# Products of ones on TensorE ahead of waits at both ends of a two-layer graph transformer

## What was changed

`ones16` is a constant tile of 128 x 128 ones. A new helper multiplies it by itself, repeated to 512 columns, into a bank whose content nobody needs at that point. It is called with 53 products before the first step, with 10 at step 2 ahead of the first attention of layer 0, and with 10, 10, 22, 12 and 30 in the last steps: ahead of the last pair's output projection, of its keys and queries in layer 1, of the last product of the pair before it, of its attention in layer 1, and of its last product. In the last steps the helper waits first for the last pair's sums of layer 0 (`o0_added`), which releases the bank.

```diff
+                def keep_clock(b, count):
+                    for _ in range(count):
+                        nc.tensor.matmul(bank[b][:], ones16[:], ones16[:].unsqueeze(1).broadcast_to([P, BANK // P, P]),
+                                         start=True, stop=True)
+
+                def keep_clock_last(count):
+                    pe.wait_ge(S["o0_added"], 2 * PAIRS)
+                    keep_clock(PE_BANKS[slot_of["o0_1"]][1], count)
...
+                    if n - 4 == PAIRS - 1:
+                        keep_clock_last(10)
                     if live(n - 4):
                         queries_keys_1(n - 4, "k1", wk1)
                         queries_keys_1(n - 4, "q1", wq1)
+                    if n == 2:
+                        pe.wait_ge(S["v0_lo"], 2)
+                        keep_clock(PE_BANKS[slot_of["v0_1"]][1], 10)
                     if live(n - 2):
                         attend_0(n - 2, 0)
...
+                    if n - 5 == PAIRS - 1:
+                        keep_clock_last(12)
                     if live(n - 5):
                         attend_1(n - 5, 0)
...
+                    if n - 2 == PAIRS - 1:
+                        keep_clock_last(10)
                     if live(n - 2):
                         output_projection(n - 2)
...
+                    if n - 5 in (PAIRS - 2, PAIRS - 1):
+                        keep_clock_last(22 if n - 5 == PAIRS - 2 else 30)
                     if live(n - 5):
                         last_product(n - 5)
...
                 pe.wait_ge(s_const, CONSTANTS)
+                keep_clock(PE_BANKS[slot_of["o0_1"]][1], 53)
                 pipeline(steps)
```

## The program it belongs to

```python
# layer 0, 8 heads of 32
attn = softmax(q @ k.T / sqrt(32))
for r in range(4):
    out += (attn * (adj == r)) @ (src @ Wv[r] + bv[r])
x = ln(src + out @ Wo + bo)
x = ln(x + gelu(x @ W1 + b1) @ W2 + b2)
# layer 1, 8 heads of 32
e = leaky_relu(q1 @ k1.T, 0.2)
h = softmax(where(adj > 0, e, -9e15)) @ v1
y = ln(concat([ln(h), x]) @ Wffn.T)
return y + x
```

## Baseline

| | before |
|---|---|
| median of 3 runs | 2367.92 us (2364.23 to 2368.27) |
| span of the profiled execution | 2366.3 us |
| PE busy | 2258.9 us (95%) |
| ACT busy | 2133.7 us (90%) |
| DVE busy | 2052.4 us (87%) |
| POOL busy | 2009.3 us (85%) |
| granted TensorE clock, 20 to 30 us | 0.93 |
| granted TensorE clock, 50 to 60 us | 0.50 |
| granted TensorE clock, 200 to 240 us | 1.00 |
| granted TensorE clock, 2310 to 2340 us | 0.67 |
| granted TensorE clock, 2340 to 2360 us | 0.50 |

### Its profile

One profiled execution on the slowest core, in us unless ns is written; L12 is line 12 of the kernel. 1 busy time (PEld: TensorE's weight loads), 2 busy tenths in 40 slices (PEclk: granted clock), 3 DMA queues, 4 the chain that ended last, 5 costly groups with the idle time before them and its releaser, 6 DMA issues.

```text
span 2366.3 us, 82433 instructions
## 1 busy us (share of the span) xinstructions
PE 2258.9 (95%) x30016; PEld 1832.0 (77%) x30016; DVE 2052.4 (87%) x5578; ACT 2133.7 (90%) x6027; POOL 2009.3 (85%) x2135
## 2 busy tenths in 40 slices
PE   3799999999999999999999999999999999999983
PEld 2578888878878878887887887887888888788762
DVE  3679999999999999999999999999999999899862
ACT  4689999999999999999999999999999999999962
POOL 5779888888988988988888898898888888898863
PEclk8999999999999999999999999999999999999996
DMA  7447667676776776767767777677676767767643
GB/s 166 83 80 126 124 120 125 117 127 122 124 128 114 127 125 117 122 122 125 123 118 130 114 125 131 112 128 124 118 122 122 127 122 115 130 117 120 117 77 63
DMA packets 950390, 280.97 MB, mean 119 GB/s; under 512 B 879073, under 2 KB 949473, under 8 KB 949986
## 3 DMA queue, kind: packets, MB, share of 16 engines
q1 hardware_dynamic: 946816, 273.32, 66.1%
q10 hardware_dynamic: 3170, 2.37, 0.4%
HBM read 40.12 MB, written 16.78 MB: 24 GB/s over the span
## 4 chain that ended last, share of the span: by engine, by line
PE 73%; POOL 9%; ACT 6%; DMA 5%; issue 4%; DVE 2%; SPq 1%; ACTq 0%; POOLq 0%; DVEq 0%
PE bank L474 58%; PE bank L575 8%; PE bank L542 4%; ACT p L773 3%; DMA pT<-p1h 3%; POOL p1h L1217 2%; POOL p0h L1217 1%; POOL edge_rows L1242 1%; PE bank L525 1%; PE bank L505 1%; POOL x_rows L1217 1%; DMA xT<-x_rows 1%; SPq L404 1%; ACT L773 1%; POOL o_rows L1217 1%
## 5 line engine op out<-in xcount | busy, mean ns | idle before, releaser
L988 DVE TENSOR_TENSOR pm<-pT,bank 128x4096 f16<-128x4096 f16 x256 | 570.2, 2269 | 4.4 <-DMA pT<-p0h 4.4
L474 PE MATMUL bank<-wv,xT 128*128 128x512 f16 (+1 forms) x2304 | 460.1, 345 | 0.0
L773 ACT ACTIVATE p<-bank,p_nmax 128x128 f32<-128x128 f32 x1024 | 365.1, 387 | 2.6 <-DVE p_nmax L979 1.9
L474 PE MATMUL bank<-yT,w 128*128 128x256 f16 x3072 | 359.5, 274 | 5.2 <-issue 2.9
L474 PE MATMUL bank<-w,h 128*128 128x256 f16 x3072 | 348.7, 274 | 0.1
L1217 POOL TENSOR_TENSOR p0h<-p,p0h 128x512 f16<-128x512 f32 x256 | 298.8, 1167 | 57.4 <-ACT p0h L846 56.8
L474 PEld LDWEIGHTS bank<-wv,xT 128*128 128x128 f16 x2304 | 213.6, 98 | 163.1 <-issue 17.8
L474 PEld LDWEIGHTS bank<-w,h 128*128 128x128 f16 x3072 | 301.7, 98 | 36.8
L474 PEld LDWEIGHTS bank<-yT,w 128*128 128x128 f16 x3072 | 296.8, 98 | 42.8 <-issue 7.4
L1217 POOL TENSOR_TENSOR h<-h_f,h 128x512 f16<-128x512 f32 (+1 forms) x257 | 298.7, 1163 | 24.8 <-ACT h L742 20.5
L760 ACT ACTIVATE p<-p,p_nmax 128x128 f32<-128x128 f32 x1024 | 318.6, 393 | 0.8 <-DVE p_nmax L973 0.8
(11 more groups left out here) (107 smaller groups left out, 4996.1 us busy)
## 6 DMA issues: line engine op xcount, KB each, us to landing
x_sb<-in_x_dram SPq DMA_DIRECT2D x64, 256.0 KB, 3.0
adj_i<-in_adj_dram SPq DMA_DIRECT2D x128, 128.0 KB, 2.6
out_dram<-x2b SPq DMA_DIRECT2D x64, 256.0 KB, 2.5
xT<-x_rows SPq DMA_TRANSPOSE x128, 3.1
pT<-p0h SPq DMA_TRANSPOSE x128, 4.6
oT<-o_rows SPq DMA_TRANSPOSE x128, 3.1
pT<-p1h SPq DMA_TRANSPOSE x128, 6.0
pm<-in_L_gnn_Wv_dram SPq DMA_DIRECT2D x4, 256.0 KB, 6.3
```

The source lines that it names most:

```text
L474: last = nc.tensor.matmul(o, l, r, start=(first and k == 0), stop=(final and k == len(todo) - 1))
L773: last = nc.scalar.activation(p0[r % 2][:, g, c], ps(f"s0_{r}")[:, at:at + P], ACT.Exp, bias=p0_nmax[:, r, g, c:c + 1], accum_out=p0_sum[: ...
L988: V_.tensor_tensor(pm0[g][:, s], pT0[g][:, s].unsqueeze(1).broadcast_to([P, REL, HEADS, P]), edges[:, g].unsqueeze(2).broadcast_to([P, REL ...
```

## On the chip

Change in run time: -0.31%.

| | before | after |
|---|---|---|
| median of 5 runs | 2367.9 us (2364.23 to 2368.27) | 2359.78 us (2356.62 to 2361.55) |
| ratio after to before | | 0.9969, 95% interval 0.9958 to 0.998 |
| span of the profiled execution | 2366.3 us | 2358.0 us |
| PE busy | 2258.9 us | 2282.7 us |
| granted TensorE clock, 2310 us to the end of the span | 0.62 | 0.83 |

The kernel is faster by 0.31% (0.2 to 0.42%). TensorE is busy 23.8 us longer, with the products of ones, and the span is 8.3 us shorter: more busy time on an engine that would otherwise have waited.

A forecast was written before the change was run, and what follows sets the result against it. The prediction held that only TensorE work run at the lower clock after idling could gain, the long middle being at full clock; 2.5 + 3 + 2.6, some 8 us, took 2367.9 to 2360 us, range 2355 to 2365.

The forecast's parts named there:

- The last product: Last steps, behind a 9.06 us wait: the last product at full clock takes 2.6 us less on the chain.
- The output projection and the keys and queries: Last steps, behind waits of 3.66 and 4.31 us: each stage about 2.3 us shorter at two in three, 3 us together.
- The discount for the keys: Last steps: the clock stays up through the gap that ten products of ones leave in two of three cases.
- The start: First two projections, 5.28 us on the chain, cost about 2.8 us at full clock; with scores and values, 2.5 us gained.
- The 22, the 12 and the ten at step 2: In the last steps the 22 and 12 bring almost nothing by themselves; the early ten, while GpSimd splits weights, bring nothing.
- The strongest way to slower: At start and end the clock does not rise under the ones: 10 + 4.5 us added, giving 2382 us.

## Afterwards

### Why the time was predicted right, with two terms of the sum wrong

The main cause of the 0.31% is the clock of TensorE behind the last waits: the products of ones keep it up, and the products behind those waits run at the full clock instead of the lower one. With only the five groups of ones in the last steps the kernel took 2361.09 us where the kernel before took 2366.78 us (ratio 0.9976, 0.9967 to 0.9985), and with only those at the start 2365.18 us (0.9998, 0.9989 to 1.0008). In the trace of the full change the last output projection, the last keys and queries and the last product run at full clock, and the time from that projection to the end is 92.32 us instead of 100.18 us. The forecast was 2360 us, within 2355 to 2365 us, and 2359.78 us was measured; of its three terms one was right, one too small, and one twice too large at the place where it should have arisen.

**The last product, forecast 2.6 us: right.** From its bias product to the end of the span took 11.92 us before and 9.30 us after. With 12 products of ones instead of 30 ahead of it, which end 3.97 us before it can start, it began at the lower clock, that stretch was 10.61 us and the kernel took 2363.21 us (ratio 0.9986, 0.9977 to 0.9995). So the clock, not the work inside the wait, is what pays.

**The output projection and the keys and queries, forecast 3 us together: mis-sized.** Each was said to save 2.3 us with a chance of two in three. Both saved in the profiled execution: 2.96 us from the projection to the keys, since the 48 feed-forward products behind it also ran at the full clock (5.40 us instead of 6.65 us) and 48 later ones for a longer part of their time (6.56 us instead of 7.07 us), and 2.24 us from the keys to the scores; 5.2 us in all. The discount for the keys was right in kind: with the two groups of ten alone the clock fell across a gap of 1.97 us and the keys took 2.25 us; with all five groups of the last steps and none at the start it was kept across 1.94 us and they took 1.47 us.

**The start, forecast 2.5 us: 1.2 us where it arises, and open at the end.** Three steps of it went wrong. The 53 products of ones were said to end near 20 us. Their length was about right (13.3 us, where 9 at 0.45 us and 44 at 0.23 us make 14.2 us), but they began at 3.72 us, not just before 6.29 us, and ended 2.56 us before the transposed x arrived; in the profiled execution the clock held for most of the keys (1.57 us) and had fallen for the queries (2.77 us). In the three other traces with this start the wait was 0.99 to 1.87 us and both ran at the full clock. Then both projections were counted as a gain because both stand on the chain of waits. ScalarE takes the queries out of their bank only after two weight conversions of 1.91 us each, so that with both at the full clock the scores began 6.78 us after the first keys' products instead of 8.02 us: 1.24 us, the keys' share alone. Last, that this would reach the end was taken for granted. The steps up to 150 us hold a row of waits of 2 to 5 us, and in several of them the clock fell in one trace or another. In the profiled kernel after, a wait of 5.16 us that began at 60 us lowered it, edge transposes and values took 1.03 and 3.99 us instead of 0.62 and 2.75 us, and a lead of 2.0 us was down to 0.2 us at 70 us. Part of that is chance: with the start alone the clock was kept in that wait (2.69 us), and the whole 1.2 us, counted from the first keys, was still there at 148 us. With 22 more products of ones placed in that wait the clock was kept there and fell in a later one of 2.32 us instead, the lead was gone by 102 us, and the kernel took 2366.78 us, as before. So the start gains 1.2 us at the first scores, half of the forecast. How much of it reaches the end stays open. Counted from the first keys' products, the second pair's output projection came 80.4 to 82.9 us later in the four traces with ones at the start and 81.6 to 83.9 us in the four without, 0.9 us apart on average and inside either group's spread. The last pair's output projection began at 2264.3 us on average in the four with ones at the start and at 2266.6 us in the four without, but the starts alone spread from 2262.96 to 2268.73 us. The 11 timed runs with the start alone don't tell it from nothing, and their interval, from 2.6 us faster to 1.9 us slower, holds the forecast too.

**The 22, the 12 and the ten at step 2, forecast nothing:** right for the first two. From the last scores to the last bias product took 37.55 us before and 37.54 us with the 22, 12 and 30 alone. The ten at step 2 weren't tried by themselves. In the profiled execution the two halves of the attention behind them took 1.90 us each instead of 2.72 us, and the lead grew from 2.0 to 2.9 us at the next scores, but the wait for ScalarE behind them took it back: it was 1.8 us at the edge transposes.

**The strongest way to slower, a clock that doesn't rise under the ones,** didn't come: thirty took 7.82 us, not 13.6 us, and 53 took 13.32 us, not 24 us. The Trainium skill, "TensorE: Matmul & The Clock Gate", Part 1, "What's actually happening", says that the throttled state is the default and activity releases it; this trace agrees, with products whose result nobody reads.

That the total hit 2360 us so closely is partly luck. In the two profiled executions two errors offset each other: 5.2 us came where 3 were forecast, and 0.4 us, all that lies ahead of the last output projection, where 2.5 were. That 0.4 us is the difference of two single executions. By the timed runs the full change (ratio 0.9969) lies 1.7 us below the last steps alone (0.9976), with intervals that overlap, so what the start brings, from nothing to the forecast 2.5 us, stays open.

What stays open: the trace gives the last steps 7.6 to 7.9 us, and the timed runs with them alone 5.7 us (3.5 to 7.8). The two halves of them, the tens alone and the 22, 12 and 30 alone, gave 3.3 and 4.2 us of trace and 2364.02 and 2364.03 us, neither told from no change (both ratios 0.9993). The clock may fall behind those waits in some executions, as it did at the keys in one trace, but how often wasn't measured. Nor was the start tried with more than 53 products.

### What to carry to other kernels

Products of ones in a wait paid where the stage behind the wait is on the chain that ends last and the ones reached close to the operand's arrival: thirty ahead of the last product with 1.37 us left gave the full 2.6 us, twelve with 3.97 us left gave half. At the start of a pipeline ask first which engine takes the faster result next; a stage on the chain of waits gives back only what that engine is free to use. And look at the waits that follow. Where another engine sets their end, faster products ahead only make the wait longer, and the clock can fall in it: near 60 us it was kept in waits of 2.2 to 2.7 us and had fallen in those of 3.7 to 5.2 us.

### What the runs showed of the hardware

The clock's fall depends on more than the length of the gap. Ahead of the last pair's keys it was kept across 1.94 us in one trace and lost across 1.97 us in another. Near 148 us all eight traces have a gap of 2.08 or 2.09 us ahead of the same projection; its twelve products took 1.48 or 1.49 us in five of them and 2.53 to 2.74 us in three. One row of the timeline of TensorE in the kernel before, at that place:

```profile
148.17 2.74 PE L474 MATMUL bank<-xT,wq 128*128 128x256 f16 x12 [2.09 <-DVE v L947]
```

and the same row in the kernel after:

```profile
147.81 1.49 PE L474 MATMUL bank<-xT,wq 128*128 128x256 f16 x12 [2.09 <-DVE v L968]
```

The products in front of it were the same and ran at full clock in both (1.47 us for the keys' twelve). The Trainium skill, "TensorE: Matmul & The Clock Gate", Part 1, "What's actually happening", says that the number of slow products at a start varies from run to run of one kernel; this agrees: the 53 products of ones took 13.32, 13.94, 13.97 and 13.64 us in the four traces that have them. A fall near 65 us, behind a wait for ScalarE, moved the pipeline by 2.4 us between kernels whose starts were identical. The kernel before spread from 2361.77 to 2370.93 us over 35 runs; that such falls make up that spread is argued, not shown. It is a reason why effects of 1 to 2 us are better read from stretches of a trace than from the times.
